# Tiles of 768 TensorE instructions, a final norm in three groups, and the first maxima on GpSimd's queue

## The diff under test

TensorE's 512-column products are cut: the projections into pieces of 256 columns (one into 256, 128 and 128 in tiles without a turn-back, all into 128 in tile 6 of a layer), the value projection into four pieces of 128 columns for each half. Before the last `xT` of stage 1 TensorE gets 226 waits on a semaphore that has long been set. The final turn-back, copy, norm and store are done in three groups of 8, 6 and 2 tiles, the first two in iterations 96 and 97 of the pipeline. The first unit's maxima go by GpSimd's queue, between its first and its second clearing, with semaphores of their own.

```diff
@@ constants
+CLOSING = {NTILE: (0, 8), NTILE + 1: (8, 14)}
+LAST = (14, 16)
@@ SyncE
-                if what == "turn":
+                if what == "turn" and (k, i[0]) != (0, 0):
                     maxima(k, k % 2, i[0])
...
-            sp.wait_ge(all_done, 1)
-            sp.dma_start(out.rearrange("b (t p) c -> p (b t) c", p=P), x[:, :, :]).then_inc(out_done, 16)
-            sp.wait_ge(out_done, 16)
+            for lo, hi in (*CLOSING.values(), LAST):
+                sp.wait_ge(all_done, hi)
+                sp.dma_start(out.rearrange("b (t p) c -> p (b t) c", p=P)[:, lo:hi], x[:, lo:hi, :]).then_inc(out_done, 16)
+            sp.wait_ge(out_done, 16 * (len(CLOSING) + 1))
@@ GpSimd
             gp.memset(arena[64:P, 8192:12288], 0.0).then_inc(stack_clear, 1)
+            gp.wait_ge(mpart_ready, 1)
+            gp.dma_start(max_parts[0:1].rearrange("g i m q -> m (g i) q"), mpart).then_inc(first_out, 16)
+            gp.wait_ge(first_out, 16)
+            gp.dma_start(qst[ROWS:ROWS + 3, 0:1, :, 0:QC],
+                         max_parts[0:1].rearrange("g i (h t) q -> i g h (t q)", h=HG)).then_inc(first_max, 16)
             for b in range(4):
                 gp.wait_ge(parts_out[b], 96)
@@ ScalarE
+            def token_major(i, lo, hi):
+
+                act.wait_ge(last_ready, i + 1)
+                for h in range(2):
+                    act.activation(x[:, lo:hi, 64 * h:64 * h + 64], bank[:, h, 0:64 * (hi - lo)].rearrange("p (t c) -> p t c", c=64),
+                                   ACT.Copy).then_inc(last_read, 1)
+
+            def final_scale(i, lo, hi):
+
+                j = 2 * NQC + i
+                act.wait_ge(mean_square, j + 1)
+                act.activation(stat[:, 5, lo:hi], stat[:, 4, lo:hi], ACT.Ln).then_inc(mean_log, 1)
+                act.wait_ge(mean_log, j + 1)
+                act.activation(stat[:, 2, lo:hi], stat[:, 5, lo:hi], ACT.Exp, scale=-0.5).then_inc(scale_ready, 1)
...
+                if n in CLOSING:
+                    token_major(n - NTILE, *CLOSING[n])
                 if on(n, 0):
                     copied(0, q_proj, q_sin, q_sq, q_copied)
...
                 act.add_instruction(mybir.InstLoadActFuncSet(name=nc.get_next_instruction_name(), act_func_set_id=6))
+                if n in CLOSING:
+                    final_scale(n - NTILE, *CLOSING[n])
@@ TensorE
+        def idle(pe, n):
+
+            for _ in range(2 * n):
+                pe.wait_ge(identb_ready, 1)
...
                 elif what == "xT":
                     c = i[0]
+                    if c == NQC - 1:
+                        idle(pe, 113)
...
+                def columns(s, b):
+
+                    if t == 6:
+                        return (128, 128, 128, 128)
+                    if (s, b) == (1, 1) and not turned_back(t):
+                        return (256, 128, 128)
+                    return (256, 256)
+
                 def project(s, b):
 
-                    return mm(bank[:, 2 * s + b, :], resid[:, own], wqk[:, 1024 * s + 512 * b:1024 * s + 512 * b + 512],
-                              start=True, stop=True)
+                    lo = 0
+                    for m in columns(s, b):
+                        o = 1024 * s + 512 * b + lo
+                        last = mm(bank[:, 2 * s + b, lo:lo + m], resid[:, own], wqk[:, o:o + m], start=True, stop=True)
+                        lo += m
+                    return last
+
+                def finish(lo, hi):
+
+                    pe.wait_ge(qT_read, 2 * NTILE)
+                    pe.wait_ge(x_done, 2 * (NTILE - NT + hi))
+                    if lo:
+                        pe.wait_ge(last_read, 2)
+                    for t in range(lo, hi):
+                        for h in range(2):
+                            r = 64 * h
+                            last = pe.transpose(bank[:, h, 64 * (t - lo):64 * (t - lo) + 64],
+                                                resid[r:r + 64, P * t + h:P * t + h + P], ident[r:r + 64, r:r + 64])
+                    last.then_inc(last_ready, 1)
...
-                    for odd in range(2):
-                        last = mm(bank[DH * odd:DH * odd + DH, 7, :], keys, wv2[:, :, odd, :], start=True, stop=True)
+                    for i in range(4):
+                        for odd in range(2):
+                            last = mm(bank[DH * odd:DH * odd + DH, 7, P * i:P * i + P], keys, wv2[:, 2 * i:2 * i + 2, odd, :],
+                                      start=True, stop=True)
                     last.then_inc(v_proj, 1)
@@ VectorE
+                if n in CLOSING:
+                    final_sums(n - NTILE, *CLOSING[n])
                 if on(n, 2):
...
+                if n in CLOSING:
+                    final_rows(n - NTILE, *CLOSING[n])
                 if on(n, 0):
                     normalised(n, 0, q_rot, q_rn, q_norm)
...
+            def final_sums(i, lo, hi):
+
+                c = slice(lo, hi)
+                ve.wait_ge(last_read, 2 * i + 2)
+                step(ve.tensor_reduce(stat[:, 0, c], x[:, c, :], AX.X, ALU.add))
+                step(ve.tensor_scalar(stat[:, 1, c], stat[:, 0, c], -1.0 / C, None, ALU.mult))
+                step(ve.tensor_tensor(z[:, c], x[:, c, :], stat[:, 1, c].unsqueeze(2).to_broadcast([P, hi - lo, C]), ALU.add))
+                step(ve.tensor_tensor(zsq[:, c], z[:, c], z[:, c], ALU.mult))
+                step(ve.tensor_reduce(stat[:, 3, c], zsq[:, c], AX.X, ALU.add))
+                ve.tensor_scalar(stat[:, 4, c], stat[:, 3, c], 1.0 / C, EPS, ALU.mult, ALU.add).then_inc(mean_square, 1)
+
+            def final_rows(i, lo, hi):
+
+                ve.wait_ge(scale_ready, 2 * NQC + i + 1)
+                for t in range(lo, hi):
+                    ve.scalar_tensor_tensor(out=x[:, t, :], in0=z[:, t, :], scalar=stat[:, 2, t:t + 1], in1=kept[:, t, :],
+                                            op0=ALU.mult, op1=ALU.add).then_inc(all_done, 1)
...
-            norm(1, x[:, :, :], z, zsq)
-            step(ve.tensor_tensor(z, z, over(4, C), ALU.mult))
-            ve.tensor_tensor(x[:, :, :], kept[:, :, :], z, ALU.add).then_inc(all_done, 1)
+            final_sums(len(CLOSING), *LAST)
+            final_rows(len(CLOSING), *LAST)
```

More of the change, by code:

```diff
@@ L380, in build @@
         parts_out = [sem(f"parts_out_{b}") for b in range(4)]
+        first_max = sem("first_max")
+        first_out = sem("first_out")
         first_in = [sem(f"first_in_{c}") for c in range(len(CHUNKS))]
@@ L571, in maxima @@
             def maxima(g, slot, u):
-                sp.wait_ge(mpart_ready, NQC * g + u + 1)
-                unit = max_parts[bass.ds(NQC * g + u, 1)]
+                n = NQC * g + u
+                sp.wait_ge(mpart_ready, n + 1)
+                unit = max_parts[bass.ds(n, 1)]
                 sp.dma_start(unit.rearrange("g i m q -> m (g i) q"), mpart).then_inc(max_out, 16)
-                sp.wait_ge(max_out, 16 * (NQC * g + u + 1))
-                wait(sp, max_in, 16 * (NQC * g + u))
+                sp.wait_ge(max_out, 16 * n)
+                wait(sp, max_in, 16 * (n - 1))
                 sp.dma_start(qst[ROWS:ROWS + 3, bass.ds(slot, 1), :, QC * u:QC * u + QC],
@@ L880, in _ @@
             flat(act, it)
[L881 to L886, removed]
+            token_major(len(CLOSING), *LAST)
+            final_scale(len(CLOSING), *LAST)
         @block.tensor
@@ L947, in scores @@
                 if (kt, h) == (0, 0):
-                    pe.wait_ge(max_in, 16 * (NQC * k + qc + 1))
+                    if (k, qc) == (0, 0):
+                        pe.wait_ge(first_max, 16)
+                    else:
+                        pe.wait_ge(max_in, 16 * (NQC * k + qc))
                 u = HG * s + h
@@ L1072, in it @@
                     project(0, 0).then_inc(q_proj, 1)
+                if n in CLOSING:
+                    finish(*CLOSING[n])
                 if on(n, 3):
@@ L1187, in _ @@
             pe.wait_ge(x_done, 2 * NTILE)
-            for t in range(NT):
+            pe.wait_ge(last_read, 2 * len(CLOSING))
+            lo, hi = LAST
+            for t in range(lo, hi):
                 for h in range(2):
                     r = 64 * h
-                    last = pe.transpose(bank[:, 2 * h + t // 8, 64 * (t % 8):64 * (t % 8) + 64],
+                    last = pe.transpose(bank[:, h, 64 * (t - lo):64 * (t - lo) + 64],
                                         resid[r:r + 64, P * t + h:P * t + h + P], ident[r:r + 64, r:r + 64])
-                    if t % 8 == 7:
-                        last.then_inc(last_ready, 1)
+            last.then_inc(last_ready, 1)
         @block.vector
@@ L1272, in split_maxima @@
                 ve.wait_ge(piece_ready, NPC * g + i + 1)
-                wait(ve, max_out, 16 * done)
+                if done == 1:
+                    ve.wait_ge(first_out, 16)
+                wait(ve, max_out, 16 * (done - 1))
                 ve.tensor_copy(mpart[:, 0, :], turned).then_inc(max_step, 1)
@@ L1461, in it @@
```

(11 more changed lines are left out.)

## The computation

```python
x = x + _layernorm(attn(_layernorm(x), Wq, bq, Wk, bk, Wv, bv, Wo, bo))
h = _layernorm(x)
for i in range(6):                       # DEPTH, 16 heads of 64, window 32
    h = attn_layer(shift_tokens(h), Wqkv[i], q_scale[i], k_scale[i], Wo[i]) + h
    h = ffn_layer(shift_tokens(h), ln_g[i], ln_b[i], W1[i], b1[i], W2[i], b2[i]) + h
x = x + _layernorm(h)
```

## Baseline

| | |
|---|---|
| median of 3 runs | 2413.99 us (2407.53 to 2414.46) |
| profiled execution | 2408.78 us, span 2407.0 us |
| granted TensorE clock, mean | 0.969 |
| instructions, all engines | 84984 |
| TensorE matmul busy | 2188.4 us (91%), 36372 matmuls and as many weight loads |
| VectorE busy | 1953.8 us (81%) |
| ScalarE busy | 1703.0 us (71%) |
| GpSimd busy | 1235.7 us (51%) |
| queue 8, instruction transfers | 288 packets, 4.72 MB |
| queue 14, instruction transfers | 88 packets, 0.72 MB |
| chain that ended last, by engine | PE 54%, DVE 18%, issue 14%, POOL 8%, ACT 5%, DMA 1% |

### Its profile

One profiled execution on the slowest core, in us unless ns is written; L12 is line 12 of the kernel. 1 busy time (PEld: TensorE's weight loads), 2 busy tenths in 40 slices (PEclk: granted clock), 3 DMA queues, 4 the chain that ended last, 5 costly groups with the idle time before them and its releaser, 6 DMA issues.

```text
span 2407.0 us, 84984 instructions
## 1 busy us (share of the span) xinstructions
PE 2188.4 (91%) x36372; PEld 1409.1 (59%) x36372; DVE 1953.8 (81%) x2629; ACT 1703.0 (71%) x3482; POOL 1235.7 (51%) x658
## 2 busy tenths in 40 slices
PE   3689999997599999999999999999999999999994
PEld 2233333332266776776676767776766777667663
DVE  7688777775588888888888888888888888888884
ACT  1245666666377877877777878878778788788783
POOL 2500101000566766666666666766666667667660
PEclk8799999999799999999999999999999999999996
DMA  4500303001011112111121112111121111211110
GB/s 123 61 1 3 42 2 42 2 2 45 14 33 29 34 42 64 35 31 33 49 57 33 32 31 60 51 29 34 33 64 42 33 32 43 63 34 33 29 34 23
DMA packets 69750, 88.80 MB, mean 37 GB/s; under 512 B 23102, under 2 KB 38524, under 8 KB 69356
## 3 DMA queue, kind: packets, MB, share of 16 engines
q1 hardware_dynamic: 63238, 73.44, 11.9%
q0 software_dynamic: 5056, 8.73, 2.8%
q10 hardware_dynamic: 1080, 1.18, 0.4%
HBM read 28.56 MB, written 4.39 MB: 14 GB/s over the span
## 4 chain that ended last, share of the span: by engine, by line
PE 54%; DVE 18%; issue 14%; POOL 8%; ACT 5%; DMA 1%; DVEq 0%; ACTq 0%; POOLq 0%; SPq 0%
PE bank L1037 9%; PE bank L1031 7%; PE bank L1052 5%; PE bank L971 5%; PE bank L931 5%; PE bank L1059 4%; PE bank L953 4%; PE bank L1046 4%; POOL arena L702 4%; PE bank L1142 3%; PE bank L1088 3%; DVE arena L1260 2%; POOL arena L723 2%; POOL arena L712 2%; DVE arena L1381 2%
## 5 line engine op out<-in xcount | busy, mean ns | idle before, releaser
L702 POOL TENSOR_TENSOR arena<-arena 128x1024 f32<-128x1024 f32 x192 | 539.3, 2809 | 167.5 <-ACT arena L788 165.5
L760 ACT ACTIVATE arena<-bank 128x512 f32<-128x512 f32 (+3 forms) x640 | 317.6, 550 | 219.2 <-PE bank L953 126.2
L1037 PEld LDWEIGHTS bank<-ident,arena 128*128 128x128 f32 x3072 | 339.7, 141 | 195.4 <-issue 106.3
L1037 PE MATMUL bank<-ident,arena 128*128 128x128 f32 x3072 | 424.1, 278 | 23.1 <-DVE arena L1394 10.7
L813 ACT ACTIVATE arena<-bank 128x512 f32<-128x512 f32 x768 | 416.7, 600 | 33.0 <-PE bank L1037 29.3
L1260 DVE TENSOR_REDUCE arena<-bank 128x1 f32<-128x1024 f32 (+7 forms) x384 | 335.4, 909 | 93.8 <-PE bank L934 52.4
L788 ACT ACTIVATE arena<-bank 128x1024 f32<-128x1024 f32 x192 | 195.4, 1018 | 282.5 <-PE bank L1031 281.8
L723 POOL TENSOR_TENSOR arena<-arena 128x1024 f32<-128x1024 f32 x96 | 182.7, 1903 | 402.0 <-ACT arena L788 402.0
L1031 PE MATMUL bank<-wqk,arena 128*128 128x512 f32 x768 | 373.7, 610 | 2.1 <-DVE arena L1352 2.1
L1381 DVE TENSOR_REDUCE arena<-arena 128x16 f32<-128x1024 f32 x192 | 233.6, 1217 | 156.1 <-POOL arena L708 144.2
L1374 DVE TENSOR_TENSOR arena<-bank,arena 128x1024 f32<-128x1024 f32 x192 | 234.2, 1220 | 8.0 <-ACT arena L788 5.1
(11 more groups left out here) (153 smaller groups left out, 3496.1 us busy)
## 6 DMA issues: line engine op xcount, KB each, us to landing
arena<-arena SPq DMA_DIRECT2D x768, 64.0 KB, 2.0
arena<-qk_parts POOLq DMA_DIRECT2D x54, 128.0 KB, 9.3
wqk<-in_L_ffn_Wqkv SPq DMA_DIRECT2D x12, 512.0 KB, 3.7
qk_parts<-arena SPq DMA_DIRECT2D x24, 128.0 KB, 2.9
wv<-in_L_ffn_Wqkv SPq DMA_DIRECT2D x6, 512.0 KB, 4.3
wo<-in_L_ffn_Wo SPq DMA_DIRECT2D x6, 512.0 KB, 3.5
w<-in_L_ffn_W SPq DMA_DIRECT2D x6, 341.0 KB, 3.3
out<-x SPq DMA_DIRECT2D x1, 1024.0 KB, 5.1
```

The source lines that it names most:

```text
L702: gp.tensor_tensor(rots[:, s], raw_qk[:, s], tab(l, t, s, 1).to_broadcast([P, H, DH]), ALU.mult).then_inc(done, 1)
L760: act.activation(ring[:, u % 8, lo:QC], bank[:, 4 + u % 3, lo:QC], ACT.Exp, scale=SCALE1).then_inc(exp_done, 1)
L1037: last = pe.transpose(bank[:, out + b, P * (i % 4):P * (i % 4) + P], src[:, i].rearrange("p h d -> p (h d)"), ident[:, :])
```

## Expected

TensorE, almost without a gap in the 96-tile loop, was taken to set the time there; 2414 - 38 (loop) + 6 (passes) - 17 (end) - 6 (start) = 2359 us, predicted as 2360, range 2336 to 2392.

## Measured

The edit saved 2.3% of the run time.

| | before | changed |
|---|---|---|
| median | 2412.1 us (2407.53 to 2414.46) | 2355.95 us (2353.24 to 2356.28) |
| ratio | | 0.9767, 95% interval 0.9749 to 0.9785 |
| span of the profiled execution | 2407.0 us | 2354.4 us |
| first projection of the loop starts | 624.6 us | 634.7 us |
| first to last projection of the loop | 1712.8 us | 1665.5 us |

The kernel before has one closing group of all 16 tiles, the changed kernel's last one has two tiles. The loop and the end gained, and the start got worse.

The account below looks back on a forecast made before the run.

Parts of the forecast that it names:

- The loop, forecast at 38 us gained: 96-tile loop: 768-instruction tiles fix the packet boundary early in both bursts, so nearly all 45 us of TensorE gaps go; 38 counted.
- The reserve taken for stops that remain: TensorE's bursts in the loop: nearly all 45 us of waits were to go, but only 38 us were counted as gain.
- The added passes, forecast at 6 us: TensorE in the loop: the splits add 128-column passes, whose halves should overlap as before; 6 us added over the loop.
- strongest way to slower: Split value products do not overlap: 1.7 us against 1.0, 192 times, +134 us, about 2487 us; slower of any kind 0.06.
- The milder one: Packet boundary fixed late in a burst: 0.7 us in each of 96 tiles, loses loop's gain and 20 us more.
- The end, forecast at 17 us gained: Final norm after the last tile: some 22 us becomes about 4 with two tiles left; 17 us net gain.
- The start, forecast at 6 us gained: First maxima's two transfers, 10.44 and 2.45 us on the chain: on their own queue perhaps half, 6 us gained.

## Looking back

### Why the prediction came out right, and where a step of it missed

**The main cause.** The kernel went from 2412 to 2356 us because TensorE no longer stops in its bursts of small products (64 products each, done as 128 matmul passes). Before, 63 stops cost 45 us of TensorE's time; all 63 stand at one and the same instruction position modulo 256, and the instruction queue moves 256 instructions a packet. At each stop TensorE goes on 1.2 to 1.6 us after such a packet has ended: it waits for code. The stop came when that position lay behind two thirds or so of a burst that runs through 256 instructions in 1.5 us. The 768-instruction tile holds the position at a harmless place: the loop from first to last projection fell from 1712.8 to 1665.5 us. With the products whole again, so that the position wanders, it took 1719.1 us and the kernel 2415.06. With everything of the change in place but the code shifted by 80 instructions, 82 of the 96 value bursts stopped, for 79.1 us, and the kernel took 2427.72 us (one run). So length and place are both needed, and the finer products by themselves bring nothing. Besides the loop's 47 us the closing stages gave 15, and the start took 10 back.

The Trainium skill ("Runtime: NRT & Kernel Launch", Instruction fetch mechanics) says that each engine's instruction store is refilled in 16 KiB blocks of 256 instructions while the current one executes, and that crossing such a boundary is mostly hidden. The 256 agree with these traces: 5.44 MB for 84984 instructions before, 4.72 MB in 288 packets. The hiding holds here for nearly every boundary early in a burst or among long products, and fails in the last third of a burst or right behind it, mostly with 0.7 to 1.5 us in the value burst.

**The loop, forecast at 38 us gained.** Right in its mechanism and 9 us short: 47.2 us. The reserve taken for stops that remain was hardly needed: three of 1.6 us in all remained inside the loop, where there had been 65 of 47 us with the two right behind a burst.

**The added passes, forecast at 6 us.** They cost nothing that shows. Sixteen passes of 128 columns of the value product take 1.09 us, as against 1.08 for four of 512, and TensorE's busy time in the loop is 1638.75 us after 1641.72. The forecast's strongest way to slower, that the split halves do not overlap and cost 134 us, did not come about. The milder one, a boundary fixed late in a burst, did not happen in this change, but was made to in the kernel with its code shifted: it cost 73 us over the loop of the changed kernel, the 47 gained and 26 more, near the 20 that the forecast named.

**The end, forecast at 17 us gained.** The final norm now covers two tiles behind the loop instead of sixteen. The traces show 17.1 us gained from the last group's first transpose on and 1.7 us lost in the draining iterations, 15.4 net; with the norm in one piece again the kernel was 13.5 us slower. The forecast is within 4 us.

**The start, forecast at 6 us gained: the step that missed.** It cost about 10 us: the loop began at 634.7 us instead of 624.6. The forecast took the first unit's transfer of its maxima as slow because of its queue, and had half of its 10.44 and 2.45 us go. On GpSimd's queue it took 11.3 us, on SyncE's 10.44, and the transfer back 3.3 us instead of 2.45. The scores could begin only 1.2 us sooner, and that because a VectorE pass ahead of the transfer took 0.17 us instead of 3.53 once GpSimd no longer cleared beside it. And GpSimd, which waited for the maxima and for the transfer, cleared, built its table and issued the second group's 18 loads 18.5 us later. The same VectorE pass of the second unit now met the table and took 3.92 us instead of 0.17, so that the second unit's transfers left 1.8 us later than before. The loads ran beside them, and the transfer back took 12.02 us instead of 2.26: until TensorE went on, the pair took 16.6 us instead of 8.4. With the first maxima on SyncE's queue again the kernel took 2349.65 us; with GpSimd's queue kept and only the 18 loads held back until the second unit's maxima had landed, it took 2343.47 us, and the pair of transfers 4.9 us. What the forecast missed is what a delayed engine does next: the work behind the wait moved into the way of the next pass and the next transfer on the chain. The Trainium skill ("DMA: Bandwidth & Descriptors", Issuing engines are not separate DMA queues) says that transfers of all issuing engines run on the same 16 DMA engines and interleave; both the unchanged first transfer and the slowed second one agree with it.

Misses offset each other in the sum: 9 us more from the loop and 6 us less for the passes against 16 us less from the start. That the total of 2360 us is closer to the measured 2356 than its terms are to theirs is luck.

With the products whole again the loop took 6 us more than before the change; 5 of them are stops, 73 for 51.6 us instead of 65 for 46.9, as the position falls elsewhere. What stays open is why a packet is late just there: in the kernel with its code shifted 13 value bursts with the position as late did not stop. That GpSimd's work lengthened the VectorE pass is read from the times that coincide and was not tried by itself.

### What to carry to other kernels

In long code written out flat, look at where "issue" ends the idle time of a fast engine, and take the stops' instruction positions modulo the packet (bytes of the instruction queue over its packets, over the bytes of one instruction): if they agree, the length of the loop body and the code ahead of it are things to tune, and free filler is there in wide products cut into narrower ones. Such a gain hangs on the position; instructions added ahead of the loop can undo it, so measure the stops again after each change. Before a transfer is moved to another engine's queue, list what that engine does behind it and which transfers its later loads will then meet.

### What the runs showed of the hardware that was not expected

- The stop depends sharply on where in a burst the boundary falls: in the value burst nothing over 0.15 us (but for one burst of 0.57) behind fewer than 87 of 128 matmuls, and 0.7 to 1.5 us in 29 of 31 bursts from there on.
- Cutting a 512-column fp32 product of 64 output rows into four pieces of 128 left its time at 1.08 to 1.09 us, although weight loads grew from 1192 to 1468 us of busy time in the loop.
- A VectorE pass over 128x16 elements took 3.53 and 3.92 us where a GpSimd clearing or table ran beside it, and 0.17 to 0.20 us in all the other units of the kernel before and the changed one.
- 18 loads of 128 KB (median 9.4 us from issue to landing) made a transfer of 12 KB take 12 us instead of 2.3 to 2.5.
- The 113 double waits ahead of the last turn of stage 1 did not show: TensorE waited 11.3 us there for VectorE with them, and 10.8 us without.
